# An attention kernel: the result's copy out of its bank goes to VectorE, the product with the inverse sums to GpSimd

**Trace summary.** The page is one execution under the profiler, slowest core; times in us unless marked ns, Lnnn a source line. Parts: engine busy times, 40 slices in busy tenths (PEclk is TensorE's granted clock), DMA queues, the critical chain, the costliest instruction groups (busy, mean ns, idle before and its releaser), DMA issues. The chain is left out here.

```text
span 3113.1 us, 76862 instructions
## 1 busy us (share of the span) xinstructions
PE 3004.5 (97%) x31964; PEld 1430.4 (46%) x31964; DVE 2845.5 (91%) x2083; ACT 2732.7 (88%) x3451; POOL 402.9 (13%) x586
## 2 busy tenths in 40 slices
PE   7998999999999999999999999999999999968998
PEld 6887333333333333333333333333333333347777
DVE  6664999999999999999999999999999999976665
ACT  5555999999999999999999999999999999944443
POOL 2122011111111111111111111111111111101111
PEclk8999999999999999999999999999999999989999
DMA  8878333233333334222432243324332233233332
GB/s 300 305 297 309 122 58 58 64 101 55 59 84 82 55 58 111 59 55 52 122 60 49 55 115 60 58 48 115 58 58 54 52 55 58 52 122 101 124 112 65
DMA packets 143283, 301.82 MB, mean 97 GB/s; under 512 B 18612, under 2 KB 115312, under 8 KB 141936
## 3 DMA queue, kind: packets, MB, share of 16 engines
q1 hardware_dynamic: 118320, 207.68, 19.5%
q0 software_dynamic: 24640, 89.53, 17.7%
HBM read 117.64 MB, written 103.81 MB: 71 GB/s over the span
## 5 line engine op out<-in xcount | busy, mean ns | idle before, releaser
L957 ACT ACTIVATE b_prob<-b_scores 128x448 f32<-128x448 f32 (+1 forms) x2800 | 2379.3, 919 | 17.9 <-PE b_scores L780 15.1
L790 PE MATMUL b_out<-b_prob,b_v_st 128*32 128x448 f32 x11200 | 1341.8, 551 | 0.8 <-ACT b_att L845 0.6
L780 PE MATMUL b_scores<-b_q_st,b_k_st 32*128 32x448 f32 x16800 | 1236.0, 395 | 13.9 <-DMA b_k_st<-k_scratch 10.5
L780 PEld LDWEIGHTS b_scores<-b_q_st,b_k_st 32*128 32x128 f32 x16800 | 695.0, 183 | 1055.6 <-ACT b_prob L957 928.2
L839 DVE TENSOR_TENSOR b_other<-b_other,b_prob 128x1792 f32<-128x1792 f32 x560 | 1131.8, 2021 | 5.9
L839 DVE TENSOR_TENSOR b_total<-b_total,b_prob 128x1792 f32<-128x1792 f32 x560 | 1128.5, 2015 | 0.0
L790 PEld LDWEIGHTS b_out<-b_prob,b_v_st 128*32 128x32 f32 x11200 | 227.7, 108 | 436.2 <-issue 426.2
L1076 POOL DMA_DIRECT2D b_total<-b_prob x55 | 46.6, 848 | 1220.2 <-ACT b_prob L957 1157.0
L576 DVE SCALAR_TENSOR_TENSOR a_parts<-a_bank,a_parts 128x448 fp32r<-128x448 f32 x112 | 69.8, 623 | 63.4 <-ACT a_parts L473 63.4
L835 DVE TENSOR_TENSOR b_total<-b_prob 128x1792 f32<-128x1792 f32 x56 | 113.4, 2024 | 14.0 <-ACT b_prob L957 14.0
L1100 POOL DMA_DIRECT2D b_inv<-inv_scratch x220 | 109.4, 503 | 117.9 <-DMA inv_scratch<-b_inv_few 110.5
(11 more groups left out here) (140 smaller groups left out, 2173.0 us busy)
## 6 DMA issues: line engine op xcount, KB each, us to landing
b_total<-b_other POOLq DMA_DIRECT2D x55, 896.0 KB, 7.0
q_scratch<-a_parts SPq DMA_DIRECT2D x56, 448.0 KB, 7.2
k_scratch<-a_parts SPq DMA_DIRECT2D x56, 448.0 KB, 6.9
b_q_st<-q_scratch SPq DMA_DIRECT2D x56, 448.0 KB, 3.5
b_total<-b_prob POOLq DMA_DIRECT2D x55, 448.0 KB, 6.6
a_x_in<-in_x SPq DMA_DIRECT2D x28, 448.0 KB, 7.3
xT_scratch<-a_xT SPq DMA_DIRECT2D x4, 3136.0 KB, 10.3
att_scratch<-b_att SPq DMA_DIRECT2D x56, 224.0 KB, 1.9
```

What stands on the lines that cost most here:

```text
L780: last = nc.tensor.matmul(scores[:, bank_of(side, h), 0:CW], k_st[g][ks][rows, cols], q_st[rows, slot, qs, :], start=n == 0, stop=n == len ...
L790: last = nc.tensor.matmul(out_ps[h * HD:(h + 1) * HD, 0:CW], v_st[g][:, kt, h * HD:(h + 1) * HD], prob[:, ring, h, :], start=kt == 0, stop ...
L957: nc.scalar.activation(prob[0:m, n % RING, to, :], scores[0:m, of, 0:CW], ACT.Exp, bias=-SHIFT) \
```

**Starting point.**

- time, median of 3: 3117.7 us (3117.51 to 3120.66)
- time of the profiled execution: 3114.79 us
- its span: 3113.1 us
- TensorE (PE) busy: 3004.5 us, 97%
- VectorE (DVE) busy: 2845.5 us, 91%
- ScalarE (ACT) busy: 2732.7 us, 88%
- GpSimd (POOL) busy: 402.9 us, 13%
- mean granted TensorE clock: 0.984

**Reference program.**

```python
scale = hd ** (-0.25)
qkv = jnp.einsum('bhwc,cd->bhwd', x, w_qkv)
qkv = qkv.reshape(b, h * w, 3, nh, hd).transpose(2, 0, 3, 1, 4)
q, k, v = (qkv[0], qkv[1], qkv[2])
attn = jnp.einsum('bnqd,bnkd->bnqk', q * scale, k * scale)
attn = jax.nn.softmax(attn, axis=-1)
out = jnp.einsum('bnqk,bnkd->bnqd', attn, v)
...
x = x + _L0_conv_ref(_gn(x), L0_conv_w_qkv, L0_conv_w_proj)
x = x + _L1_conv_ref(_gn(x), L1_conv_Wf, L1_conv_bf, L1_conv_Wg, L1_conv_bg, L1_conv_Wh, L1_conv_bh)
```

**Change tried.** ScalarE's copy of b_out to b_att, after tile 1 of the next unit, becomes a copy by VectorE in the unit itself, behind the addition of tile 22 and ahead of that of tile 23, the last one. VectorE's product of b_att with the spread inverse sums becomes one by GpSimd, which runs it as soon as the spread inverses have landed; only the last unit's product stays on VectorE. The waits follow: the first weighted values of a unit now wait for VectorE's copy, and the store of b_att for GpSimd's product.

```diff
-    SUMS_AT, INVERT_AT, SCALE_AT = 2, 9, 17
-    LATE_SUMS, LATE_INVERT, LATE_SCALE = 13, 19, NK - 1
+    SUMS_AT, INVERT_AT, COPY_AT = 2, 9, NK - 3
+    LATE_SUMS, LATE_INVERT = 13, 19
...
-        summed, sum_copied, out_copied = sem("summed", "PE"), sem("sum_copied", "ACT"), sem("out_copied", "ACT")
-        inverted, scaled = sem("inverted", "DVE"), sem("scaled", "DVE")
+        summed, sum_copied = sem("summed", "PE"), sem("sum_copied", "ACT")
+        inverted, scaled, scaled_pool = sem("inverted", "DVE"), sem("scaled", "DVE"), sem("scaled_pool", "POOL")
+        out_freed = sem("out_freed", "DVE")
...
-                sp.wait_ge(scaled, START + u + 1)
+                if u < by_pool:
+                    sp.wait_ge(scaled_pool, START + u + 1)
+                else:
+                    sp.wait_ge(scaled, START + u - by_pool + 1)
...
-        def weighted_values(pe, u, g, kt, ring):
+        def weighted_values(pe, u, g, kt, ring, freed):
 
             pe.wait_ge(exps, START + 2 * (NK * (u + 1) + kt + 1))
             if kt == 0:
-                pe.wait_ge(out_copied, START + 1 * u)
+                pe.wait_ge(freed, START + 1 * u)
...
-            copy(att[:, slot, :], out_ps[:, 0:CW]).then_inc(out_copied, 1)
+            copy(att[:, slot, :], out_ps[:, 0:CW]).then_inc(out_freed, 1)
...
-                        if u and kt == LAG - 1:
-                            copy_out(act, nc.scalar.copy, u - 1, (u - 1) % 2, (u - 1) // 2)
                     u = UNITS
-                    copy_out(act, nc.scalar.copy, u - 1, (u - 1) % 2, (u - 1) // 2)
...
-                            v = unit_at(u, kt, SCALE_AT, LATE_SCALE)
-                            if v is not None:
-                                dve.wait_ge(inv_loaded, 16 * HG * (v + 1))
-                                scale_att(dve, v, v % 2)
-                    invert_all(dve, UNITS - 1, (UNITS - 1) % 2)
+                            if kt == COPY_AT:
+                                copy_out(dve, nc.vector.tensor_copy, u, u % 2, u // 2)
+                    invert_all(dve, UNITS - 1, (UNITS - 1) % 2, scaled_pool, UNITS - 1)
...
-                        pool.wait_ge(scaled, START + u)
+                        pool.wait_ge(scaled_pool, START + u)
                         for h in range(HG):
                             pool.dma_start(inv[h * HD:(h + 1) * HD, :], d["inv"][u, h:h + 1].broadcast_to([HD, CW])) \
                                 .then_inc(inv_loaded, 16)
+
+                    def scale_by_inverse(u):
+                        pool.wait_ge(inv_loaded, 16 * HG * (u + 1))
+                        pool.wait_ge(out_freed, START + u + 1)
+                        nc.gpsimd.tensor_tensor(att[:, u % 2, :], att[:, u % 2, :], inv[:], ALU.mult) \
+                            .then_inc(scaled_pool, 1)
...
                             spread_inverse(u - 2)
+                            scale_by_inverse(u - 2)
                     fetch_sums(UNITS - 2)
                     spread_inverse(UNITS - 2)
+                    scale_by_inverse(UNITS - 2)
```

More of the change, by code:

```diff
@@ L714, in branch, with loads @@
                 exact()
-        def loads(sp, per_unit):
+        def loads(sp, per_unit, by_pool):
             def load_k(b, g):
@@ L852, in scale_att, with invert_all @@
         def scale_att(dve, u, slot):
-            dve.wait_ge(out_copied, START + 1 * (u + 1))
+            dve.wait_ge(out_freed, START + 1 * (u + 1))
             nc.vector.tensor_tensor(att[:, slot, :], att[:, slot, :], inv[:], ALU.mult).then_inc(scaled, 1)
-        def invert_all(dve, u, slot):
+        def invert_all(dve, u, slot, used, count):
             dve.wait_ge(sum_copied, START + 1 * (u + 1))
-            dve.wait_ge(scaled, START + 1 * u)
+            dve.wait_ge(used, START + 1 * count)
             nc.vector.reciprocal(inv[:], sums[:]).then_inc(inverted, 1)
@@ L869, in _ @@
                     sp.sem_inc(s, START)
-                branch(sp, lambda: loads(sp, NK), lambda: loads(sp, 2 * NK))
+                branch(sp, lambda: loads(sp, NK, UNITS - 1), lambda: loads(sp, 2 * NK, 0))
             @block.tensor
@@ L896, in values @@
                             pe.wait_ge(v_loaded[g][PIECE.index(kt)], START + 16 * (b + 1))
-                        weighted_values(pe, u, g, kt, n % RING)
+                        weighted_values(pe, u, g, kt, n % RING, out_freed)
                     pe.sem_inc(pv_done, NK)
@@ L935, in unit @@
                             if kt:
-                                weighted_values(pe, u, g, kt - 1, (kt - 1) % RING)
-                        weighted_values(pe, u, g, NK - 1, (NK - 1) % RING)
+                                weighted_values(pe, u, g, kt - 1, (kt - 1) % RING, out_freed)
+                        weighted_values(pe, u, g, NK - 1, (NK - 1) % RING, out_freed)
                         row_sums(pe, u, slot, slot, 1, (NK - 1) % RING)
@@ L1057, in unit @@
                         copy_sums(dve, v.tensor_copy, u, 1)
-                        invert_all(dve, u, slot)
+                        invert_all(dve, u, slot, scaled, u)
                     dve.sem_inc(added, ADDS)
```

**Effect.** The kernel now needs 1.5% more time.

The changed kernel took 3163.78 us (median of 4, 3160.11 to 3165.66), the kernel before 3117.89 us (median of 4, the first 3 and one more). The ratio is 1.0148, 95% interval 1.0132 to 1.0164: slower by 46 us. The profiled execution took 3162.55 us, its span 3160.8 us at a mean granted clock of 0.984, as before.

The account below looks back on a forecast made before the run. ScalarE's back-to-back exponentials set attention's pace, with VectorE almost without slack. ScalarE's saved copy gives about zero and VectorE's hold-up 0.95 us a unit, 52 us, against 3117 us unhindered: forecast 3170 us, range 3114 to 3184.

Parts of the forecast that it names:

- ScalarE's saved copy gains nothing: Unit's boundary: taking the 0.54 us copy off ScalarE gains about zero, as its sums copy already waits 0.26 us for TensorE.
- VectorE trades a product of 0.62 us for a copy of the same price, and the copy just comes in time: VectorE in a unit: copy estimated at 0.62 us, ending near 1531.3, just before TensorE's next first values at 1531.40.
- GpSimd's product stops VectorE for its length: Beside VectorE's additions: GpSimd's product takes 1.06 us; a full standstill costs 55 us, a partial one, taken as 0.95 a unit, 52.
- the case without any hindrance: Strongest way to the other side: engines don't hinder each other, copy ends in time, 3117 us; outcome "same" had chance 0.25.
- The hint that it leaned on: Where GpSimd computes beside VectorE, a normalisation took 597 ns against 510 ns for the same shape later, suggesting hindrance.
- What VectorE loses reaches the end through the first weighted values, which wait for its copy: Next unit's start: TensorE's first values wait for VectorE's copy, the score tile behind feeds ScalarE; loss lands almost one to one.

**Why the prediction was right.**

The main cause of the 46 us: GpSimd's product, 128x448 with both operands in SBUF, and VectorE's additions, which also read two operands from SBUF, shut each other out, and VectorE, almost without idle time, lost 0.95 us in nearly every unit (54 additions of 2.97 us in place of 2.02). With the product cut to 1 column and all else as in the changed kernel, the time fell from 3163.8 to 3113.9 us, that of before (ratio 1.0000). With a GpSimd memset of nearly the same length (1051 ns), which reads nothing, behind the 1-column product the time was that of before too (ratio 0.9994), and the additions kept their 2.02 us. The Trainium skill, page "SBUF — State Buffer", section "Who interferes with whom", states such a rule: a VectorE instruction with two SBUF inputs contends with a GpSimd instruction that reads SBUF, not with one that only writes it. The trace agrees, with 2.97 us beside the product against 2.02 beside the memset.

1. *ScalarE's saved copy gains nothing.* Right. The prediction read it from the 0.26 us that ScalarE's copy of the row sums, the next step at a unit's boundary, already waited for TensorE before. After, that wait is 0.60 us in a unit; with both VectorE and ScalarE relieved of the copy and the product, but for one column, the unit stayed at 43.48 us.

2. *VectorE trades a product of 0.62 us for a copy of the same price, and the copy just comes in time.* Right: the copy took 0.61 us, and with the one-column product TensorE waited for it only once, 0.2 us in 2300. With the copy put on VectorE and the product left there too, the unit grew by 0.46 us (43.94 us) and the time by 0.70%: the balance has no slack in it.

3. *GpSimd's product stops VectorE for its length.* Right in kind, a little large in size. The prediction took 1.06 us, half of a product of twice the size. Measured: 54 additions of 2.97 us in place of 2.02, so 0.95 us each. Of this 0.89 us reached the unit (44.37 against 43.48), where the prediction had settled on 0.95: 55 x 0.89 = 49 us, and 46 us measured, against 52 forecast. That the additions lost just 0.95 us, too, is luck: the prediction chose the figure between no loss and the whole product, and for the unit, not for the additions. Its range, 3114 to 3184 us, held the case without any hindrance as well (3117 us), so it is the lengthened additions, and not the time inside the range, that bear the mechanism out. The hint that it leaned on, a normalisation of 597 ns in the first part against 510 ns later, was not tested and may have another cause; the additions themselves now show the hold.

4. *What VectorE loses reaches the end through the first weighted values, which wait for its copy.* True of the changed kernel, where TensorE waited 34.9 us for the copy between 400 and 2700 us. But it isn't the reason that the loss is paid at all. With the copy back on ScalarE and the product on GpSimd the kernel still took 3153.4 us, 1.21% more than before: there VectorE needed 43.82 us for a unit where the rest took 43.48, and its delay came out at the transfer that merges a unit's last tile (27.6 us of ScalarE's waits, against 2.8 before). With the product cut to one column as well, that kernel took 3111.1 us, no more than before. Ahead of these runs VectorE's idle time before, in the two groups that open a unit (14.0 + 6.4 us), had been taken for a slack of 0.37 us in each of 55 units; but between 400 and 2700 us VectorE idled 3.0 us in all, and the rest lay at the start of attention. VectorE's work in a unit filled the unit already, so what is added to it is paid, wherever its copy stands.

What stays open: whether it is GpSimd's reading alone that shuts VectorE out, since the memset neither reads nor multiplies; and when GpSimd gets its turn between two additions (most products wait out one addition, three of 330 many). With the copy on ScalarE, such a long wait held up a store and cost ScalarE 7.1 us with the whole product and 6.1 us with one column, so it can't be charged to the product's length.

**What to carry to other kernels.**

Before work goes from VectorE to a GpSimd that looks idle (13% here), see what VectorE does in that time: where, as here, it adds two SBUF operands back to back, a GpSimd product of two SBUF operands costs VectorE nearly its whole length, here 0.95 us of 1.13, for a product that VectorE does in 0.62. And a copy taken off a busy engine was worth nothing where a later instruction of that engine already waited for something else; the wait just ahead of that instruction (0.26 us before, 0.60 after) told it. Idle time of a group must be placed in time before it is called slack a unit.

**What the runs showed of the hardware.**

- The hold isn't seen as idle time: the profile counts it as busy time of both. The product's mean is 2156 ns after, where the shortest took 1.13 us; with one column it still lasts 1170 ns on average, up to 2.08 us, where the shortest took 0.19 us: the rest is waiting for an addition to end.
- While VectorE runs additions back to back, GpSimd may be kept out for much longer than one of them: one product lasted 18.19 us with the copy on ScalarE, one of a single column 17.14 us there, and one of a single column 13.13 us ahead of the memset. All three ended only when VectorE paused for another wait. The other 327 products of these traces took at most 3.05 us.
- A memset of GpSimd of 1051 ns beside the same additions left them at 2018 and 2013 ns.
